# Dividing attention outputs by their row sums: through DRAM and POOL in place of TensorE transposes and VectorE

### Which function is being tuned?

```python
xn = (x - mean(x)) / sqrt(var(x) + 1e-5)
Q, K, V = split(xn @ w_qkv)                  # 16 heads of 8
Q, K = rope(Q), rope(K)
attn = softmax(causal(Q @ K.T * 8 ** -0.5))  # per batch and head, 512 x 512
s = (attn @ V) @ w_proj + b_proj             # heads put side by side
wg, wu, wd = w_gate / 127, w_up / 127, w_down / 127
f = (silu(xn @ wg.T) * (xn @ wu.T)) @ wd.T   # hidden size 384
return x + s * silu(f)
```

### What does the change do?

The outputs of a batch are no longer transposed for the division, except for the last batch, which keeps the old chain with banks of its own. For the other batches SyncE writes each half of the copied outputs to DRAM (`stage`), reads the sums back as a tile `LS` of 128 x 64 and the values as a tile `FT` with one column of the projection's input per partition. VectorE inverts `LS` in the third step of the next batch; the inverses go to DRAM (`rstage`) and come back spread over the 8 partitions of each head as `SU`. POOL multiplies `FT` by `SU` into `AT` at the end of the fourth step, and TensorE projects at the end of the first step of the batch after that, one batch later than that product's step. For the last but one batch, the product stands ahead of the last mask of the last step with scores, and the projection at the head of the step behind it. The ring of banks has 45 places for a batch in place of 48. Left out of the diff are the semaphores and who frees which place of the ring.

```diff
--- before.py
+++ after.py
...
+        FT, SU, LS, LR = sb("FT", [P, S]), sb("SU", [P, S]), sb("LS", [P, S // DH]), sb("LR", [P, S // DH])
+        stage = nc.dram_tensor("stage", (2, P, S), fp32, kind="Internal").ap()
+        rstage = nc.dram_tensor("rstage", (H, S), fp32, kind="Internal").ap()
...
@@ -185,11 +194,7 @@
                 ITEMS.append(("exp", g_, k_))
                 if k_ == 2:
                     ITEMS.append(("shift", g_, 0))
-                if k_ == 4 and g_ % 2 == 1:
-                    ITEMS.append(("sums", g_, 0))
-                if k_ == 4 and g_ == 2:
-                    ITEMS.append(("back", g_, 0))
-                if k_ == 9 and g_ == 2:
+                if k_ == 9 and g_ == 0:
                     ITEMS.append(("proj", g_, 0))
...
@@ -304,6 +302,13 @@
             def step(b, g):
                 if not isinstance(b, int) or b >= 0:
                     load_aug(b, g + 3)
+                moves = not isinstance(b, int) or 1 <= b < B
+                if g == 1 and moves:
+                    stage_o(b - 1, 1)
+                if g == 3 and (not isinstance(b, int) or 0 <= b < B - 1):
+                    stage_o(b, 0)
+                if g == 3 and moves:
+                    spread_r(b - 1)
                 if exists(b, g + 1):
                     gn = g + 1
                     wait_apart(sp, mt_copied, b * NG + gn + 1, wi_in, 48)
@@ -312,13 +317,40 @@
                         first = HALF * r + SHIFT_ROW
                         sp.dma_start(QA[first:first + SHIFTS, gn % NG, :, :].rearrange("a h (i q) -> a (h i) q", q=P),
                                      mT[24 * r:24 * r + 24, gn % 2, :]).then_inc(shift_in[gn % 2], 16)
+                if g == 1 and moves:
+                    move_o(b - 1)
+                if g == 2 and moves:
+                    stage_r(b - 1)
                 if isinstance(b, int) and b == 0 and g == 0:
                     sp.wait_ge(parts_written, 144 * B)
                 if isinstance(b, int) and b == -1 and g == 3:
                     write_parts(B - 1)
-                if g == 0 and (not isinstance(b, int) or b >= 2):
+                if g == 1 and (not isinstance(b, int) or 2 <= b < B):
                     store(b - 2)
+            def stage_o(b, half):
+                wait_apart(sp, o_copied, b * 2 + half + 1, wi_in, 48)
+                wait_apart(sp, moved, b * 32, wi_in, 48)
+                sp.dma_start(stage[half], OS).then_inc(staged, 16)
+            def move_o(b):
+                wait_apart(sp, staged, b * 32 + 32, wi_in, 48)
+                wait_apart(sp, divided, b, wi_in, 48)
+                rows = stage.rearrange("f (n k d) s -> k d (f n) s", k=2, d=DH)
+                sp.dma_start(LS[:, :], rows[1, 0].rearrange("h (c w) -> h c w", c=DH)).then_inc(moved, 16)
+                sp.dma_start(FT[:, :], rows[0].rearrange("d h s -> h d s")).then_inc(moved, 16)
+            def stage_r(b):
+                wait_apart(sp, inverted, b + 1, wi_in, 48)
+                wait_apart(sp, spread, b * 16, wi_in, 48)
+                sp.dma_start(rstage.rearrange("h (c w) -> (h c) w", c=DH), LR[:, :]).then_inc(r_staged, 16)
+            def spread_r(b):
+                wait_apart(sp, r_staged, b * 16 + 16, wi_in, 48)
+                wait_apart(sp, divided, b, wi_in, 48)
+                sp.dma_start(SU[:, :], rstage.rearrange("h (o s) -> h o s", o=1)
+                             .broadcast_to([H, DH, S])).then_inc(spread, 16)
             def store(b):
                 wait_apart(sp, f_ready, b + 1, wi_in, 48)
@@ -333,7 +365,9 @@
             with sp.Fori(1, B - 1) as b:
                 write_parts(b)
             attention_steps(sp, step)
-            store(B - 1)
+            store(B - 2)
+            sp.wait_ge(last_ready, 1)
+            sp.dma_start(out_v[:, NT - TB:NT, :], FT[:, :].rearrange("p (t d) -> p t d", t=TB)).then_inc(out_written, 16)
             wait(sp, out_written, 16 * B)
...
@@ -417,14 +451,23 @@
                     if j == 2 and exists(b, g + 2):
                         shift_parts(b, g + 2)
+                    if j == 2 and g == 3 and isinstance(b, int) and b == B - 1:
+                        divide(b - 1)
                     if exists(b, g):
                         wait_apart(pool, exp_done, b * (TILES * NG) + TILES * g + after, pool_prep, PREPARED)
                         blk = PT[:, g % 2, :, KEY_COL[j]:KEY_COL[j] + P]
                         nc.gpsimd.affine_select(out=blk, in_=blk, compare_op=ALU.is_ge, fill=0.0, base=0,
                                                 pattern=[[0, GH], [1, P]],
                                                 channel_multiplier=-1).then_inc(masked, 1)
-                if g == 3 and (not isinstance(b, int) or 1 <= b < B):
-                    finish(b - 1)
+                if g == 3 and (not isinstance(b, int) or 1 <= b < B - 1):
+                    divide(b - 1)
+                if g == 0 and (not isinstance(b, int) or b >= 2):
+                    finish(b - 2)
+            def divide(b):
+                wait(pool, spread, b * 16 + 16)
+                wait(pool, proj_done, b)
+                nc.gpsimd.tensor_tensor(AT[:, :], FT[:, :], SU[:, :], ALU.mult).then_inc(divided, 1)
             def finish(b):
                 wait(pool, s_ready, b + 1)
...
@@ -535,7 +578,10 @@
             def copy_o(b, half):
                 wait(act, pv_done, b * (4 * NG) + 8 * half + 8)
-                wait(act, tr_done, b * 2 + half)
+                if isinstance(b, int) and b == B - 1 and half == 1:
+                    wait(act, tr_done, 1)
+                else:
+                    wait(act, staged, b * 32 + 16 * half)
                 nc.scalar.activation(OS[:, :], bank[O_BANK][:, :], ACT.Copy).then_inc(o_copied, 1)
...
@@ -556,10 +602,6 @@
                         nc.scalar.activation(dst, src, ACT.Exp, scale=SCALE).then_inc(exp_done, 1)
                     if k == 2 and exists(b, g + 1):
                         copy_shift(b, g + 1)
-                    if k == 4 and g == 2 and (not isinstance(b, int) or b >= 1):
-                        wait(act, ant_done, b)
-                        wait(act, proj_done, b - 1)
-                        nc.scalar.activation(AT[:, :], at("back", g), ACT.Copy).then_inc(at_copied, 1)
                 if isinstance(b, int) and b == -1 and g == 3:
                     mid_parts(B - 1)
                 if g == 0 and (not isinstance(b, int) or b >= 1):
...
@@ -568,6 +610,9 @@
                     copy_o(b, 0)
             attention_steps(act, step, tail)
+            act.wait_ge(ant_done, 1)
+            act.wait_ge(proj_done, B - 1)
+            nc.scalar.activation(AT[:, :], m_ps[1][:, 0, :], ACT.Copy).then_inc(at_copied, 1)
...
@@ -698,25 +743,27 @@
                 rest_of(B - 1)
-            def normalise(b, half):
-                wait(dve, norm_ready, b * 2 + half)
-                wait(dve, tr_done, b * 2 + half + 1)
-                v = at("sums", 3 if half == 0 else 1).rearrange("p (t e w) -> p t e w", t=TB, w=2 * DH)
+            def invert_sums(b):
+                wait(dve, moved, b * 32 + 32)
+                nc.vector.reciprocal(LR[:, :], LS[:, :]).then_inc(inverted, 1)
+            def projected(b, src, dst):
+                wait(dve, proj_done, b + 1)
+                nc.vector.tensor_tensor(dst, src.rearrange("p (t d) -> p t d", t=TB),
+                                        bias[:, :].rearrange("p (o d) -> p o d", o=1).broadcast_to([P, TB, D]),
+                                        ALU.add).then_inc(s_ready, 1)
+            def normalise_last(half):
+                wait(dve, norm_ready, half)
+                dve.wait_ge(tr_done, half + 1)
+                v = m_ps[0][:, half, :].rearrange("p (t e w) -> p t e w", t=TB, w=2 * DH)
                 nc.vector.reciprocal(rl[:, :, :], v[:, :, :, DH]).then_inc(rl_ready, 1)
-                wait(dve, rl_ready, b * 2 + half + 1)
-                wait(dve, ant_done, b)
+                dve.wait_ge(rl_ready, half + 1)
                 nc.vector.tensor_tensor(AN[:, :, 64 * half:64 * half + 64].rearrange("p t (e d) -> p t e d", d=DH),
                                         v[:, :, :, 0:DH],
                                         rl[:, :, :].rearrange("p t (e o) -> p t e o", o=1).broadcast_to([P, TB, 8, DH]),
                                         ALU.mult).then_inc(norm_ready, 1)
-            def projected(b):
-                wait(dve, proj_done, b + 1)
-                wait(dve, f_ready, b)
-                nc.vector.tensor_tensor(sS[:, :, :], at("proj", 2).rearrange("p (t d) -> p t d", t=TB),
-                                        bias[:, :].rearrange("p (o d) -> p o d", o=1).broadcast_to([P, TB, D]),
-                                        ALU.add).then_inc(s_ready, 1)
             def row_max(b, g, t):
                 n = b * (M_TILES * NG) + M_TILES * g + t
@@ -741,20 +788,24 @@
                 for t in range(M_TILES):
                     if exists(b, g + 2):
```

(89 more changed lines are left out.)

### What did one profiled run look like?

One profiled execution on the slowest core, in us unless ns is written; L12 is line 12 of the kernel. 1 busy time (PEld: TensorE's weight loads), 2 busy tenths in 40 slices (PEclk: granted clock), 3 DMA queues, 4 the chain that ended last, 5 costly groups with the idle time before them and its releaser, 6 DMA issues.

```text
span 356.1 us, 11016 instructions
## 1 busy us (share of the span) xinstructions
PE 319.6 (90%) x3529; PEld 168.1 (47%) x3529; DVE 277.6 (78%) x396; ACT 250.1 (70%) x479; POOL 155.8 (44%) x326
## 2 busy tenths in 40 slices
PE   0699999999976669999999999999999999999882
PEld 0465566665652324444444545544543543544332
DVE  3797565675689739999999999999899899899112
ACT  1576664665632638898788888897887887888950
POOL 5000333203334414554484485385475465556550
PEclk9999999999995559999999999999999999999995
DMA  7900368665446721221231141132113113211002
GB/s 206 239 0 2 98 177 204 168 165 142 119 128 172 182 87 49 82 59 48 64 106 50 50 115 52 46 89 76 46 60 97 54 47 85 80 46 34 3 0 61
DMA packets 33951, 31.94 MB, mean 90 GB/s; under 512 B 5462, under 2 KB 27398, under 8 KB 33926
## 3 DMA queue, kind: packets, MB, share of 16 engines
q1 hardware_dynamic: 33174, 30.73, 32.0%
q10 hardware_dynamic: 752, 0.89, 0.9%
HBM read 16.53 MB, written 14.68 MB: 88 GB/s over the span
## 4 chain that ended last, share of the span: by engine, by line
PE 61%; DVE 10%; issue 9%; POOL 7%; SPq 5%; ACT 3%; DMA 3%; POOLq 1%; DVEq 1%
PE o_ps L875 14%; PE bank L834 9%; PE m_ps L857 7%; PE bank L781 5%; PE m_ps L853 4%; PE m_ps L794 3%; PE m_ps L797 3%; DVE rmax L730 3%; SPq L289 3%; POOL PT L423 3%; PE bank L910 2%; DMA PT<-in_w_down 2%; ACT PT L556 2%; PE bank L808 2%; PE m_ps L803 2%
## 5 line engine op out<-in xcount | busy, mean ns | idle before, releaser
L556 ACT ACTIVATE PT<-bank 128x512 f32<-128x512 f32 x320 | 169.9, 599 | 33.8 <-PE bank L834 32.1
L423 POOL TENSOR_SCALAR_AFFINE_SELECT PT<-PT 128x512 f32<-128x512 f32 x128 | 79.6, 637 | 87.3 <-ACT PT L556 87.3
L834 PE MATMUL bank<-QA,KA 51*128 51x384 bf16 (+3 forms) x512 | 101.7, 306 | 2.8 <-DMA QA<-mT 0.9
L875 PE MATMUL o_ps<-PT,Vb 128*32 128x512 f32 (+3 forms) x1024 | 89.3, 445 | 0.2 <-POOL PT L423 0.2
L857 PE MATMUL m_ps<-KA,QA 48*128 48x384 bf16 (+3 forms) x512 | 81.7, 311 | 0.0
L730 DVE TENSOR_REDUCE rmax<-m_ps 128x2 f32<-128x1024 f32 x64 | 75.5, 1220 | 6.4 <-PE m_ps L857 6.2
L853 PE MATMUL m_ps<-fall,pick 64*128 64x128 bf16 (+1 forms) x640 | 60.5, 214 | 9.2 <-DMA KA<-scratch 5.2
L732 DVE TENSOR_REDUCE rmax<-m_ps 128x2 f32<-128x768 f32 x64 | 61.1, 955 | 9.2 <-PE m_ps L857 7.8
L370 POOL TENSOR_TENSOR parts<-rest,parts 128x1024 f32 (+1 forms) x8 | 21.2, 2650 | 81.6 <-ACT parts L490 81.6
L834 PEld LDWEIGHTS bank<-QA,KA 51*128 51x128 bf16 x512 | 37.0, 95 | 41.3 <-ACT PT L556 13.7
L853 PEld LDWEIGHTS m_ps<-fall,pick 64*128 64x128 bf16 x640 | 31.0, 96 | 35.7 <-issue 17.3
(11 more groups left out here) (88 smaller groups left out, 355.0 us busy)
## 6 DMA issues: line engine op xcount, KB each, us to landing
QA<-scratch SPq DMA_DIRECT2D x64, 96.0 KB, 2.4
KA<-scratch SPq DMA_DIRECT2D x64, 96.0 KB, 2.4
scratch<-parts SPq DMA_DIRECT2D x8, 384.0 KB, 3.8
scratch<-parts SPq DMA_DIRECT2D x16, 192.0 KB, 3.7
scratch<-parts SPq DMA_DIRECT2D x24, 128.0 KB, 2.6
x_all<-in_x SPq DMA_DIRECT2D x4, 512.0 KB, 9.0
scratch<-parts SPq DMA_DIRECT2D x8, 256.0 KB, 3.5
out_y<-rops SPq DMA_DIRECT2D x8, 256.0 KB, 2.4
```

The lines of the kernel that those rows point to most:

```text
L423: nc.gpsimd.affine_select(out=blk, in_=blk, compare_op=ALU.is_ge, fill=0.0, base=0, pattern=[[0, GH], [1, P]], channel_multiplier=-1).then ...
L556: nc.scalar.activation(dst, src, ACT.Exp, scale=SCALE).then_inc(exp_done, 1)
L834: last = nc.tensor.matmul(at("exp", g, k)[:, col:col + S - P * j], KA[at_row:at_row + rows, g, h // 2, P * j:P * (j + 1)], QA[at_row:at_ro ...
L875: last = nc.tensor.matmul(bank[O_BANK][32 * c:32 * c + 32, P * j:S], Vb[:, j, half, c, gl, :], PT[:, gg % 2, c, KEY_COL[j]:KEY_COL[j] + S ...
```

### What were the times without the change?

| | before |
|---|---|
| median of 3 runs | 357.92 us (357.7 to 358.85) |
| the profiled execution | 357.83 us |
| its span in the trace | 356.1 us |
| busy in the span: TensorE, VectorE, ScalarE, POOL | 319.6, 277.6, 250.1, 155.8 us |
| busy in the 40 us from 220 to 260 us, the same engines | 39.38, 37.07, 33.68, 21.69 us |
| mean DMA rate in that stretch | 61 GB/s |
| the chain that ended last | TensorE 61%, VectorE 10% |

### Did it help?

The edit saved 3.2% of the run time.

| | before | after |
|---|---|---|
| median | 358.19 us (4 runs, 357.70 to 358.85) | 346.71 us (4 runs, 346.29 to 347.29) |
| ratio | | 0.9679 (0.9656 to 0.9703) |
| span of the profiled execution | 356.1 us | 344.6 us |
| busy: TensorE, VectorE, ScalarE, POOL | 319.6, 277.6, 250.1, 155.8 us | 307.8, 269.5, 244.1, 164.5 us |
| mean DMA rate | 90 GB/s | 115 GB/s |

The kernel is 3.2% faster, 11.5 us, where 8.2 us were forecast; 346.71 us lies inside the range of 344.5 to 355.5 us. In the groups of runs further down the kernel before had medians of 357.72 to 358.67 us, so a difference between two kernels of different groups is good to about 1 us.

A forecast was written before the change was run, and what follows sets the result against it. VectorE's row maxima were taken to set the pace of the attention, with TensorE also nearly full. From 357.9 us, seven batches at -1.4 us (-9.8 us) and +1.6 us at the end gave 349.7 us, range 344.5 to 355.5 us.

The forecast's parts named there:

- VectorE's maxima set the pace, and the change takes a net 1.0 us a batch from it: Attention, VectorE: two normalisations, together 1.44 us, go and a reciprocal of 0.4 to 0.7 us comes; net about -1.0 us.
- Twelve transposes less shorten VectorE's wait of 0.70 us for a tile, by 0.4 us a batch: Attention, TensorE: dropping twelve transposes, about 2 us, shortens VectorE's wait for a maximum tile; 0.4 us taken per batch.
- The wait ahead of the bias add stays: Attention, VectorE: the wait ahead of the bias add is not shortened, because the projection still ends a step.
- Sum of a batch: -1.4 us: Attention: each of seven batches gets 1.4 us shorter, -9.8 us in all.
- The end costs 1.6 us more: End of kernel: POOL's product ahead of the last mask, up to 1.3 us, delays TensorE's projection and last values; +1.6 us.
- The transfers fit on the queue; if not, 1.6 us a batch are lost: Fourth step's DMA queue: five added transfers fit; a late shift transfer would cost 11.2 us, about 361 us; slower: chance 0.12.

### Why was the prediction right, and where its reasons were not?

**The main cause of the 11.5 us** (358.19 to 346.71 us) is that VectorE and TensorE both gave up work, 7.9 us; the rest is that two output operations of POOL left a bad place, 4.0 us. The runs size both; the new division itself gives some 0.8 us of it back.

- *VectorE and TensorE both gave up work.* With work of the size of VectorE's normalisations put back, the changed kernel took 354.74 us (8.0 us more); with twelve transposes a batch put back 351.56 us (4.9 us more); with both 354.65 us (7.9 us more). So from a kernel with both, taking away the transposes alone gives nothing that the times show (354.65 to 354.74 us), taking away VectorE's work alone gives 3.1 us (to 351.56 us), and taking away both gives 7.9 us. In the traces the stretch of 28 steps from the fourth maximum tile to the 32nd says the same with less scatter: 190.45 us with both, 1.3 us less without the transposes, 4.3 us less without VectorE's work, and 9.0 us less without either.
- *Two output operations of POOL left a bad place.* In the kernel before, the gate product and the addition of x stood at the end of a batch's fourth step. They made POOL late for the shift parts of the next step, TensorE waited 0.46 us for these, and VectorE 0.70 us for its next maximum tile, once in each of six batches. With these operations alone moved to the end of the next first step, where the change has them, the kernel before took 353.89 us in place of 357.88 us: 4.0 us in the times (ratio 0.9877, 0.9814 to 0.9940), 3.7 us in the stretch of 28 steps.

The chain 357.9 to 353.9 (operations moved) to 354.7 (division by way of DRAM, with the old work of both engines kept) to 346.7 us (that work gone) adds up to the result within the scatter of the runs; in the stretch of 28 steps it is 193.1 to 189.4 to 190.5 to 181.5 us. ScalarE's copy of the transposed outputs is left out at both ends of the last link, so it has no part in the 7.9 us.

**Point by point.**

- *VectorE's maxima set the pace, and the change takes a net 1.0 us a batch from it.* Right. Two normalisations of 0.72 us went and a reciprocal came, 0.46 us from its start (271.00) to the next (271.46), which was forecast at 0.4 to 0.7 us. The step hidden in it, that VectorE's net is then gained in full, holds only because TensorE was relieved too: with each normalisation cut from 0.72 to 0.29 us in the kernel before, a batch lost 0.45 us where VectorE had lost 0.86 us of work.
- *Twelve transposes less shorten VectorE's wait of 0.70 us for a tile, by 0.4 us a batch.* This step failed. With nine of the twelve transposes taken out of the kernel before, the wait stayed at 0.70 us and the time at a ratio of 0.9997 (0.9962 to 1.0032). The wait came from POOL's output operations, and all of it went with them: the second step of a batch went from 7.45 to 6.79 us. The prediction named the move of these operations and gave it no price.
- *The wait ahead of the bias add stays.* Nearly: 0.69 us became 0.47 us, a small gain that was not forecast.
- *Sum of a batch: -1.4 us.* Measured 27.83 to 26.03 us, -1.8 us. The missing term is that of POOL: -1.0 us for VectorE's work, -0.66 us for POOL's operations, -0.22 us for the wait ahead of the bias add and +0.29 us for a transfer that came late (below) make -1.6 us, and the remaining 0.2 us is not accounted for. That the forecast came within 3.0 us of the measured time is in part luck: the 0.4 us a batch given to the transposes stood for a wait that was another's, and happened to lie near it.
- *The end costs 1.6 us more.* Mechanism right, size off: the product stands between the last masks, TensorE waits 1.53 us for it, and the last copy of outputs starts 1.2 us later relative to the last maximum. In this execution 0.86 us came back because the last projection took 1.08 us and not 1.94 us. The granted clock was 0.93 in the last 6.6 us, mostly the upper of TensorE's two levels (2.4 GHz), where in the kernel before it was 0.52 in the last 8.1 us, the level of 1.2 GHz; in both, TensorE had been running in short pieces with waits of 0.7 to 1.1 us between them. The changed kernel with one transfer moved had its last projection at the low level again (granted 0.50, 1.94 us), so this gain is not one of the change. The Trainium skill ("TensorE: Matmul & The Clock Gate", Part 1) says that the array's clock drops to half when the engine idles, and that the point at which it switches varies from run to run; the traces agree.
- *The transfers fit on the queue; if not, 1.6 us a batch are lost.* The mechanism was real, and small. The change adds six transfers a batch (two of outputs to DRAM, the sums and the values back, the inverses out and back) and not the five that were counted. In the fourth step 256 KB of outputs and 256 KB of inverses were issued at 196.46 and 197.05 us, ahead of the shift transfer at 197.89 us, and once TensorE had to wait 1.32 us for this. With the inverses issued behind it the first step took 6.07 us in place of 6.36 us and its longest 6.34 us in place of 7.47 us, 2.4 us over the 28 steps. By the times alone (344.88 us against 346.71 us) this is not shown, as the intervals overlap (0.9632, 0.9575 to 0.9690, against 0.9679, 0.9656 to 0.9703). The Trainium skill ("DMA: Bandwidth & Descriptors", Queues, rings and completion order) says that on each DMA engine descriptors are consumed in the order of the ring; that a small transfer behind two large ones lands late agrees with it.

What is left open: why the wait ahead of the bias add fell by 0.22 us. It was the same 0.47 us with both works put back, and 0.68 us still in the kernel before with the output operations moved; so it belongs to the new division or the new place of the projection, and no run parts these two.

### What carries over to other kernels?

Where two engines are both nearly full and feed each other tile by tile, ask of each piece of work what is gained without it while the other engine keeps its own: here one piece alone was worth nothing that the times show, the other alone 3.1 us, and both together 7.9 us. A wait of the pacing engine is to be followed back through all engines to what was late, here VectorE to TensorE to POOL to two output operations, which need nothing but a later place. A long entry in the list of waits can cost nothing. TensorE's weight load stood 0.76 us for VectorE's normalisation in the kernel before; with such a wait put into the kernel that has both works again (1.00 us at the weight load, where it was 0.62 us for ScalarE without it) the time stayed, 354.40 us against 354.65 us.

### What did the runs show of the hardware that was not expected?

- POOL took 1.26 us for a product of two fp32 tiles of 128x512 in SBUF, where VectorE took 0.69 us for the same shape with the gate, a factor of 1.8. The Trainium skill ("GPSIMD Engine Reference", Engine selection) puts POOL at about half VectorE's speed with two inputs; the traces agree.
- A VectorE product of 128x256 with both inputs in SBUF took longer while POOL was at work. In the three runs where such products were put back (14 each), the eight with POOL idle took 0.42 to 0.43 us, the five that began 0.3 us into a mask of POOL 0.59 to 0.61 us, and the one that began 0.4 us into it 0.46 to 0.48 us. The product of the kernel before has one input in PSUM, and took 0.42 us beside a mask too (from 340.18 us, the mask from 339.85 us). So these runs put back up to 0.9 us more in all than was taken away.
- The reciprocal of 128x64 fp32 took 0.54 to 0.55 us and the one of 128x32 0.35 us.
- Before the attention the same first stage ended anywhere within 1.9 us (107.35 to 109.21 us at the same tile) in ten traces whose first stage has the same instructions, which is more than some of the effects sought. The times contain this scatter; the stretch of 28 steps does not.
